# Layer 1 of a two-layer graph kernel: two runs turned, then the same two mixed, with row guards kept as constant columns

## The chip, the cores and the metric

The kernel runs on one core of a Trainium2 chip. Its time is the device time of one execution in microseconds, the median of several runs. The core has five engines with a queue each: TensorE (PE, its weight loads PEld), VectorE (DVE), ScalarE (ACT), GpSimd (POOL), and SyncE (SP), which here issues the DMAs.

## The reference, cut to what matters

There are 8192 nodes with 128 features and an adjacency matrix. Layer 0 takes the maximum over a node's neighbours. Layer 1 is a graph attention layer, and the change lies in it alone:

```python
h = input @ W
e = leaky_relu((h[:M] @ a_src)[:, None] + (h @ a_dst)[None, :], negative_slope=0.2)
valid = (adj[:M] > 0) & (h.sum(axis=1) != 0)[None, :]
att = softmax(where(valid, e, NEG), axis=1)
L = valid.sum(axis=1)
top = att.max(axis=1)
attention = where(att >= 1e-4, att, 0.0) * L[:, None]
attention = where((top > 1e-4)[:, None], attention, 0.0)
h1 = elu(h[:M] + attention @ h)
x = layernorm(x + h1)          # after either layer
```

## The kernel before, in words

Layer 1 starts at about 4620 us. It goes through 64 row tiles of 128 nodes. For a tile, `wts[:, par]` holds 128 x 8192 weights in fp32, in 4 pieces of 2048 columns; two tiles share the two halves of the buffer by parity `par`. Each piece passes through these steps.

- VectorE `open_columns` (L1077; L1082 for piece 3) makes the leaky scores. For piece 3, ScalarE's `bend` (L575) goes before it. `close_columns` (L1092) subtracts the penalty of missing edges and keeps the row maximum of the piece.
- ScalarE `count` (L581) counts by the sign and writes its scrap into the penalty buffer of the piece, `exps` (L588) takes the exponential with the row's shift and sums.
- VectorE's row steps (L1113 to L1134) make the threshold and the factor of a row. `threshold` (L1141) sets small weights to zero, a pass for each piece.
- TensorE `turn` (L821) transposes 8 blocks of 128 columns into PSUM: a run, j = 0 to 7, two runs a piece. ScalarE `take_turned` (L595) copies the run to `wT`, and `mix` (L829) multiplies the 8 blocks with `hid` and adds up in PSUM. In the loop turning j stands ahead of mixing j - 2.
- `finish` (L1151 to L1175, seven steps, ScalarE's `elu` in L600 between the second and third) adds the residual, centres the row and sums its squares.

The engines work in a software pipeline written out by hand. In the period t, `dve_period` and `act_period` handle the thresholds and the turning of tile t - 1, the last piece and the exponentials of tile t, the first three pieces of tile t + 1, and the finish of tile t - 2. Each engine executes its list strictly in order, and semaphores with running numbers stand between them: `turned` (a piece of `wts` may be overwritten), `turned_out` and `mixed` (PSUM and `wT`), `thr_done`, `exp_done`, `shift_ready`, `counted`, `fin_step`. `carry` is a bare semaphore increment that takes one of two waits of an instruction.

SP loads each piece's penalties from DRAM into one of three buffers (`load_pen`, L363) once the counts named by `counts_in` are through. Pieces 1 and 3 share a buffer.

TensorE, PSUM and `wT` of two runs are shared by all tiles; SP's list of loads runs in the order of pieces 0 to 3.

Of the kernel before, what the change touches and what calls it, by code (L numbers as in the profile page):

```python
# [35 lines left out]
def resnorm_graph_kernel(nc, x, adj, W, a, out):  # L36
# [22 lines left out]
    with ctx:  # L59
# [73 lines left out]
        wT = sb1("wT", [P, 2, WIDE], F32)  # L133
        dmax4 = sb1("dmax4", [P, 2, PIECES], F32)
        cnt4 = sb1("cnt4", [P, 2, PIECES], F32)
        sum4 = sb1("sum4", [P, 2, PIECES], F32)
        col = sb1("col", [P, 2, 12], F32)
# [3 lines left out]
        t_q = x_all[:, NBLK - 1, :]  # L141
        mean = sb1("mean", [P, 2], F32)
        var_all = sb1("var_all", [P, NT], F32)
# [80 lines left out]
        dmax_ready = sem("dmax_ready")  # L224
        shift_ready = sem("shift_ready")
        exp_done = sem("exp_done")
# [13 lines left out]

        THR_STEPS = 8
        FIN = 7
        QT = NT // 4
# [176 lines left out]
        def _(act):  # L420
# [157 lines left out]
            def count(t, par, k):  # L578

                act.wait_ge(logit_ready, PIECES * t + k + 1)  # L580
                act.activation(pen[:, pen_of[k], :], wts[:, par, k * PW:(k + 1) * PW], ACT.Sign, bias=half[:, 0:1],  # L581
                               accum_out=cnt4[:, par, k:k + 1]).then_inc(counted, 1)

            def exps(t, par, k):
                w = wts[:, par, k * PW:(k + 1) * PW]
                act.wait_ge(shift_ready, t + 1)
                act.wait_ge(counted, PIECES * t + k + 1 + COUNT_CREDIT)
                act.activation(w, w, ACT.Exp, bias=col[:, par, 2:3],  # L588
                               accum_out=sum4[:, par, k:k + 1]).then_inc(exp_done, 1)

# [64 lines left out]
        def _(pe):  # L655
# [177 lines left out]
            with pe.Fori(0, NT // 2) as i:  # L833
                for par in range(2):
                    t = 2 * i + par
                    for j in range(RUNS + 2):
                        if j < RUNS:
                            turn(t, par, j)
                        if j >= 2:
                            mix(t, par, j - 2)  # L840


        @block.vector
        def _(dve):
# [222 lines left out]
            dve.wait_ge(low_ready, 1)  # L1067

            def open_columns(t, par, k):

# [14 lines left out]
            def close_columns(t, par, k):  # L1085

                n = PIECES * t + k
                w = wts[:, par, k * PW:(k + 1) * PW]
                dve.wait_ge(leaky_ready, n + 1)
                dve.wait_ge(pen_in[pen_of[k]], (32 * t + 16 * (k // 2) if pen_of[k] == 1 else 16 * t) + 16)  # L1090
                carry(dve)
                dve.tensor_tensor_reduce(w, w, pen[:, pen_of[k], :], 1.0, FLOOR,  # L1092
                                         ALU.subtract, ALU.max, dmax4[:, par, k:k + 1]).then_inc(logit_ready, 1)
# [6 lines left out]
            def shift(t, par):  # L1100

                dve.wait_ge(dmax_ready, t + 1)
                dve.tensor_scalar(col[:, par, 2:3], col[:, par, 0:1], NO_LOGIT, -1.0, ALU.max, ALU.mult
                                  ).then_inc(shift_ready, 1)

            def row_step(t, n, par):
# [4 lines left out]
                if n == 1:  # L1111
                    dve.wait_ge(exp_done, PIECES * (t + 1))
                    dve.tensor_reduce(cl(3), sum4[:, par, :], AX_X, ALU.add).then_inc(thr_step, 1)  # L1113
                elif n == 2:
                    dve.wait_ge(thr_step, THR_STEPS * t + 1)
                    dve.tensor_scalar(cl(4), cl(3), TINY, THR, ALU.max, ALU.mult).then_inc(thr_step, 1)
                elif n == 3:
                    dve.wait_ge(thr_step, THR_STEPS * t + 2)
                    dve.tensor_scalar(cl(3), cl(3), TINY, None, ALU.max).then_inc(thr_step, 1)
                elif n == 4:  # L1120
                    dve.wait_ge(counted, PIECES * (t + 1) + COUNT_CREDIT)
                    dve.tensor_reduce(cl(7), cnt4[:, par, :], AX_X, ALU.add).then_inc(thr_step, 1)
                elif n == 5:
                    dve.wait_ge(thr_step, THR_STEPS * t + 3)
                    dve.reciprocal(cl(5), cl(3)).then_inc(thr_step, 1)
                elif n == 6:
                    dve.wait_ge(thr_step, THR_STEPS * t + 4)
                    dve.tensor_scalar(cl(9), cl(7), 0.5, 0.5 * N, ALU.mult, ALU.add).then_inc(thr_step, 1)
                elif n == 7:
                    dve.wait_ge(thr_step, THR_STEPS * t + 5)  # L1130
                    dve.scalar_tensor_tensor(cl(6), cl(5), THR, cl(5), ALU.is_gt, ALU.mult).then_inc(thr_step, 1)
                else:
                    dve.wait_ge(thr_step, THR_STEPS * t + 7)
                    dve.tensor_tensor(cl(8), cl(6), cl(9), ALU.mult).then_inc(thr_step, 1)  # L1134

# [7 lines left out]
            def finish(t, n, par):  # L1143
# [16 lines left out]
                elif n == 4:  # L1160
                    dve.wait_ge(fin_step, FIN * t + 4)
                    carry(dve)
                    dve.scalar_tensor_tensor(t_q, t_q, -1.0, x1, ALU.add, ALU.add,
                                             accum_out=mean[:, 0:1]).then_inc(fin_step, 1)
                elif n == 5:
                    dve.wait_ge(fin_step, FIN * t + 5)
                    dve.tensor_scalar(mean[:, 1:2], mean[:, 0:1], 1.0 / F, None, ALU.mult).then_inc(fin_step, 1)
                elif n == 6:
                    dve.wait_ge(fin_step, FIN * t + 6)
                    carry(dve)  # L1170
                    dve.tensor_scalar(x1, t_q, mean[:, 1:2], None, ALU.subtract).then_inc(fin_step, 1)
                else:
                    dve.wait_ge(fin_step, FIN * t + 7)
                    carry(dve)
# [3 lines left out]
            def dve_period(t, par, old, cur, new):  # L1178
# [8 lines left out]
                if old:  # L1187
                    for n in range(3, 7):
                        row_step(t - 1, n, prev)
                if cur:  # L1190
                    close_columns(t, par, 3)
                if old:
                    row_step(t - 1, 7, prev)
# [82 lines left out]
```

## Time and profile before

| | |
|---|---|
| median of 3 runs | 6652.46 us (6651.33 to 6658.04) |
| the profiled execution | 6652.77 us |
| its span, first to last instruction | 6651.0 us |
| busy, share of the span: PE, DVE, ACT | 87%, 91%, 74% |
| mean granted TensorE clock | 0.95 |

Layer 0 takes the first 4500 us, then comes a short stage for the first layer norm and the hidden matrix, and layer 1 has the last 2000 us. A share over the span mixes all three, so the rows further down are taken from layer 1. In a row of the timeline stand start, duration, engine, line, operation, output and inputs, and in brackets the idle time before it with what ended it. Matmuls and VectorE steps overlap their neighbours a little, so the distance between two starts is what an operation costs in a sequence, and it is somewhat less than its duration. The granted clock is 1.00 at 2.4 GHz and 0.50 at 1.2 GHz.

### The profile page before, as it was taken

The numbers are of one execution on the slowest core, as the hardware profiler recorded it, in microseconds if no ns is written. First come the engines' busy times: TensorE is split into PE (matmuls) and PEld (weight loads), VectorE is DVE, ScalarE is ACT, GpSimd is POOL, SyncE is SP. The second block draws the span as 40 slices with busy tenths as digits, with TensorE's granted clock in tenths as the row PEclk, the third lists the DMA queues.
The fourth block names the chain that finished last, engine by engine and source line by source line (L and its number), as shares of the span: only waits on it lengthen the run. The fifth ranks groups of instructions, "written<-read, shape, count | busy, mean of one in ns | idle before, by whom it ended". The sixth has DMA issues, their size and how long they took to land.

```text
span 6651.0 us, 124560 instructions
## 1 busy us (share of the span) xinstructions
PE 5777.4 (87%) x34535; PEld 3505.1 (53%) x34535; DVE 6073.3 (91%) x7121; ACT 4909.3 (74%) x7996; POOL 5.9 (0%) x35
## 2 busy tenths in 40 slices
PE   4999989999999999999999999995777777777777
PEld 2444434444444444444444444444777777777776
DVE  7999989999999999998999899996999999999997
ACT  6777767767777777776777677674888888888886
POOL 0000000000000000000000000000000000000000
PEclk9999999999999999999999999997888888888888
DMA  3333333333333333333333333332222221222222
GB/s 105 102 96 94 97 86 92 95 90 93 94 93 94 96 94 92 102 99 88 99 94 103 91 93 97 91 93 75 70 70 69 69 69 63 73 66 69 69 66 64
DMA packets 313712, 574.54 MB, mean 86 GB/s; under 512 B 35634, under 2 KB 169542, under 8 KB 312902
## 3 DMA queue, kind: packets, MB, share of 16 engines
q1 hardware_dynamic: 304244, 561.01, 29.8%
q8 instruction: 325, 5.32, 0.3%
q10 hardware_dynamic: 8658, 4.23, 0.3%
q14 instruction: 485, 3.97, 0.2%
HBM read 422.60 MB, written 141.43 MB: 85 GB/s over the span
## 4 chain that ended last, share of the span: by engine, by line
PE 65%; DVE 15%; issue 11%; ACT 5%; DVEq 2%; ACTq 0%; DMA 0%; SPq 0%
PE ps L683 43%; PE ps L829 10%; DVE best L918 6%; PE ps L821 6%; PE ps L666 3%; PE ps L675 3%; DVE best L935 3%; DVE wts L1141 2%; ACT wts L575 2%; ACT wT L595 2%; ACT pen L581 1%; DVEq L261 0%; DVE sel_all L907 0%; DVEq L984 0%; PE ps L782 0%
## 5 line engine op out<-in xcount | busy, mean ns | idle before, releaser
L683 PE MATMUL ps<-sel_all,parts 128*128 128x512 bf16 x15600 | 3778.1, 382 | 127.3 <-DVE best L918 100.6
L918 DVE TENSOR_TENSOR best<-best,ps 128x1024 f32<-128x1024 f32 x2048 | 2482.8, 1218 | 150.3 <-PE ps L683 126.2
L683 PEld LDWEIGHTS ps<-sel_all,parts 128*128 128x128 bf16 x15600 | 1462.4, 98 | 1808.3 <-DVE best L918 260.2
L448 ACT ACTIVATE code<-ps 128x512 bf16<-128x512 f32 x1050 | 623.8, 594 | 1103.7 <-PE ps L675 1005.4
L829 PE MATMUL ps<-hid,wT 128*128 128x128 f32 x8192 | 1086.6, 292 | 43.6 <-ACT wT L595 43.6
L829 PEld LDWEIGHTS ps<-hid,wT 128*128 128x128 f32 x8192 | 1048.8, 209 | 55.4 <-ACT wT L595 55.4
L821 PE MATMUL ps<-identf,wts 128*128 128x128 f32 x4096 | 580.6, 292 | 423.4 <-DVE wts L1141 423.4
L907 DVE TENSOR_SCALAR sel_all<-code,cap_k 128x2560 bf16<-128x2560 bf16 x833 | 735.2, 883 | 59.6 <-DVE best L935 42.9
L821 PEld LDWEIGHTS ps<-identf,wts 128*128 128x128 f32 x4096 | 505.5, 151 | 438.7 <-DVE wts L1141 388.0
L449 ACT ACTIVATE sel_all<-ps,edge 128x512 bf16<-128x512 f32 x1050 | 713.4, 679 | 0.0
L595 ACT ACTIVATE wT<-ps 128x1024 f32<-128x1024 f32 x512 | 518.3, 1028 | 255.9 <-PE ps L829 251.7
L443 ACT ACTIVATE adj_t<-ps 128x512 bf16<-128x512 bf16 x1050 | 614.2, 585 | 115.7 <-PE ps L666 114.8
L926 DVE TENSOR_TENSOR best<-best,ps 128x512 f32<-128x512 f32 x1024 | 699.3, 683 | 0.0
L436 ACT ACTIVATE pen_o<-adj_i,big 128x635 bf16<-128x635 int32 x844 | 693.7, 822 | 0.0
L431 ACT ACTIVATE adj_b<-adj_i 128x635 bf16<-128x635 int32 x844 | 615.5, 729 | 0.0
L1141 DVE SCALAR_TENSOR_TENSOR wts<-wts,col 128x2048 f32<-128x2048 f32 x256 | 600.7, 2347 | 2.3
L581 ACT ACTIVATE pen<-wts,half 128x2048 bf16<-128x2048 f32 x256 | 514.5, 2010 | 114.2 <-DVE dmax L1092 114.2
L1092 DVE CUSTOM_DVE_ANT_0 wts<-wts,pen 128x2048 f32<-128x2048 f32 x256 | 586.2, 2290 | 10.5 <-DVE wts L1077 1.5
L666 PEld LDWEIGHTS ps<-ident,adj_b 128*128 128x128 bf16 x4200 | 322.6, 99 | 363.4 <-issue 98.6
L588 ACT ACTIVATE wts<-wts,col 128x2048 f32<-128x2048 f32 x256 | 511.9, 2000 | 0.0
L666 PE MATMUL ps<-ident,adj_b 128*128 128x128 bf16 x4200 | 410.4, 221 | 104.5 <-issue 70.7
L1077 DVE SCALAR_TENSOR_TENSOR wts<-dcol,s_all,dlow 128x2048 f32<-128x2048 f32 x192 | 450.4, 2346 | 0.2 <-DVE dlow L1066 0.2
(136 smaller groups left out, 2754.9 us busy)
## 6 DMA issues: line engine op xcount, KB each, us to landing
adj_i<-in_adj SPq DMA_DIRECT2D x848, 317.5 KB, 3.3
pen_scratch<-pen_o SPq DMA_DIRECT2D x844, 158.8 KB, 3.3
pen<-pen_scratch SPq DMA_DIRECT2D x256, 512.0 KB, 4.4
m_x<-in_x SPq DMA_DIRECT2D x16, 256.0 KB, 3.7
dcol<-d_scratch SPq DMA_DIRECT2D x16, 256.0 KB, 3.3
out_x<-x_all SPq DMA_DIRECT2D x4, 1024.0 KB, 7.5
x_all<-in_x ACTq DMA_DIRECT2D x13, 280.0 KB, 4.3
counts<-code SPq DMA_DIRECT2D x209, 5.0 KB
```

Source lines behind the costliest of these rows:

```text
L436: act.activation(pen_o[:, t, :], adj_i[:, t, :], ACT.Relu, bias=big[:, 0:1], scale=-BIG).then_inc(pen_made, 1)
L448: act.activation(code[:, three_apart[g], q, :], ps_c[:, :], ACT.Copy).then_inc(code_ready, 1)
L449: act.activation(first[:, three_apart[g], q, :], ps_c[:, :], ACT.Relu, bias=edge[:, 0:1]).then_inc(first_ready, 1)
L595: act.activation(wT[:, j % 2, :], ps[:, 2 * ring[j]:2 * ring[j] + 2, :].rearrange("p a b -> p (a b)"), ACT.Copy).then_inc(turned_out, 1)
L666: last = pe.transpose(ps_t[:, h + t * P:h + (t + 1) * P], adj_b[:, two_apart[g], t, q, :], ident[:, :])
L683: last = pe.matmul(dst, parts[:, part, blk, :], picked, start=(part == 0), stop=(part == 2))
L821: last = pe.transpose(ps[:, 2 * ring[j] + i // 4, (i % 4) * P:(i % 4 + 1) * P], wts[:, par, b * P:(b + 1) * P], identf[:, :])
L829: last = pe.matmul(po[par], wT[:, j % 2, i * P:(i + 1) * P], hid[:, b, :], start=(b == 0), stop=(b == NT - 1))
L907: dve.tensor_scalar(sel[:, k - 1, :, :], code[:, three_apart[g], :, :], cap_k[:, k:k + 1], 128.0 - k, ALU.min, ALU.is_equal).then_inc(sel_ ...
L918: dve.tensor_tensor(acc, acc, got, ALU.max).then_inc(pair_kept[p], 1)
L926: dve.tensor_tensor(best[:, 4, :], best[:, 4, :], ps_g[:, 4, :], ALU.max).then_inc(solo_kept, 1)
L1141: dve.scalar_tensor_tensor(w, w, col[:, par, 4:5], w, ALU.is_ge, ALU.mult).then_inc(thr_done, 1)
```

## The change

TensorE turns the two runs of a piece and then mixes these two, piece by piece. On VectorE the last threshold pass stands before the opening of piece 1, the openings of pieces 1 and 2 before the penalty passes of pieces 1 and 2, and the third finish step earlier. The partial results of the rows get a fifth column that holds a constant guard (the least logit, the node count, a tiny sum), so that the steps which applied those guards are gone: row steps 8 to 6, no shift step; finish steps 7 to 6, since the division of the mean moves into the centring. On ScalarE the copies stand in pairs, the exponentials of pieces 2 and 3 behind the last copies, then the bend and the counts of pieces 1 and 2. Pieces 0 and 2 share a penalty buffer, piece 3 has its own, and the loads wait for other counts. The core of the diff, renamings left out:

```diff
-        THR_STEPS = 8
-        FIN = 7
+        THR_STEPS = 6
+        FIN = 6
-        pen_of = [0, 1, 2, 1]
-        counts_in = [1, 4, 3, 6]
+        pen_of = [0, 1, 0, 2]
+        counts_in = [3, 2, 5, 4]
@@ act_period
                     exps(t, par, 0)
                 if old:
                     take_turned(t - 1, 2)
-                if cur:
-                    exps(t, par, 1)
-                if old:
                     take_turned(t - 1, 3)
                 if old >= 2:
                     elu(t - 2)
                 if cur:
-                    exps(t, par, 2)
+                    exps(t, par, 1)
                 if old:
                     take_turned(t - 1, 4)
+                    take_turned(t - 1, 5)
                 if new:
                     count(t + 1, 1 - par, 0)
                 if old:
-                    take_turned(t - 1, 5)
+                    take_turned(t - 1, 6)
+                    take_turned(t - 1, 7)
                 if cur:
+                    exps(t, par, 2)
                     exps(t, par, 3)
-                if old:
-                    take_turned(t - 1, 6)
-                if new:
-                    count(t + 1, 1 - par, 1)
-                if old:
-                    take_turned(t - 1, 7)
                 if new:
                     bend(t + 1, 1 - par)
+                    count(t + 1, 1 - par, 1)
                     count(t + 1, 1 - par, 2)
@@ tensor
-                    for j in range(RUNS + 2):
-                        if j < RUNS:
+                    for k in range(PIECES):
+                        for j in range(HALF * k, HALF * (k + 1)):
                             turn(t, par, j)
-                        if j >= 2:
-                            mix(t, par, j - 2)
+                        for j in range(HALF * k, HALF * (k + 1)):
+                            mix(t, par, j)
@@ vector
+            dve.memset(dmax5[:, :, PIECES:PIECES + 1], NO_LOGIT).then_inc(guarded, 1)
+            dve.memset(cnt5[:, :, PIECES:PIECES + 1], float(N)).then_inc(guarded, 1)
+            dve.memset(sum5[:, :, PIECES:PIECES + 1], TINY).then_inc(guarded, 1)
-                dve.tensor_reduce(col[:, par, 0:1], dmax4[:, par, :], AX_X, ALU.max).then_inc(dmax_ready, 1)
+                dve.tensor_reduce(col[:, par, 2:3], dmax5[:, par, :], AX_X, ALU.max, negate=True).then_inc(dmax_ready, 1)
-                    dve.tensor_scalar(cl(3), cl(3), TINY, None, ALU.max).then_inc(thr_step, 1)
-                    dve.tensor_scalar(cl(9), cl(7), 0.5, 0.5 * N, ALU.mult, ALU.add).then_inc(thr_step, 1)
-                    dve.tensor_tensor(cl(8), cl(6), cl(9), ALU.mult).then_inc(thr_step, 1)
+                    dve.scalar_tensor_tensor(cl(8), cl(6), 0.5, cl(7), ALU.mult, ALU.mult).then_inc(thr_step, 1)
-                    dve.tensor_scalar(mean[:, 1:2], mean[:, 0:1], 1.0 / F, None, ALU.mult).then_inc(fin_step, 1)
-                    dve.tensor_scalar(x1, t_q, mean[:, 1:2], None, ALU.subtract).then_inc(fin_step, 1)
+                    dve.scalar_tensor_tensor(x1, total[:, 0:1].broadcast_to([P, F]), -1.0 / F, t_q, ALU.mult, ALU.add
+                                             ).then_inc(fin_step, 1)
@@ dve_period
                 if cur:
                     row_max(t, par)
                 if old:
-                    row_step(t - 1, 8, prev)
-                if cur:
-                    shift(t, par)
+                    row_step(t - 1, 6, prev)
...
                 if new:
                     close_columns(t + 1, prev, 0)
-                    open_columns(t + 1, prev, 1)
                 if out_of:
                     finish(t - 2, 3, par)
                 if old:
                     threshold(t - 1, prev, 3)
+                if new:
+                    open_columns(t + 1, prev, 1)
                 if out_of:
                     finish(t - 2, 4, par)
                 if new:
-                    close_columns(t + 1, prev, 1)
+                    open_columns(t + 1, prev, 2)
                 if out_of:
                     finish(t - 2, 5, par)
                 if new:
-                    open_columns(t + 1, prev, 2)
+                    close_columns(t + 1, prev, 1)
                 if out_of:
                     finish(t - 2, 6, par)
                 if new:
                     close_columns(t + 1, prev, 2)
-                if out_of:
-                    finish(t - 2, 7, par)
```

## Rows read from the trace of the kernel before

**Rows 1.** Waits, 5200 to 6500: engine, line, awaited: total us, times, longest.

```profile
PE ps L821 <- DVE wts L1141: 256.1, 43, 6.0
ACT wT L595 <- PE ps L829: 163.1, 43, 3.8
```

**Rows 2.** All starts of the first row step, L1113, over the whole execution.

```profile
L1113 DVE TENSOR_REDUCE col<-sum x64: 150/153/156, 4669.4 to 6600.9; 128x1 f32<-128x4 f32 x64
```

**Rows 3.** Timeline of VectorE, one period of layer 1: start, us, line, operation.

```profile
5805.30 0.15 DVE L1113 TENSOR_REDUCE col<-sum 128x1 f32<-128x4 f32 x1
5805.67 2.35 DVE L1141 SCALAR_TENSOR_TENSOR wts<-wts,col 128x2048 f32<-128x2048 f32 x1
5808.94 2.29 DVE L1082 SCALAR_TENSOR_TENSOR wts<-dcol,wts 128x2048 f32<-128x2048 f32 x1 [0.92 <-ACT wts L575]
5811.15 0.15 DVE L1119 TENSOR_SCALAR col<-col 128x1 f32<-128x1 f32 x1
...
5811.71 2.29 DVE L1092 CUSTOM_DVE_ANT_0 wts<-wts,pen 128x2048 f32<-128x2048 f32 x1
...
5814.31 2.34 DVE L1141 SCALAR_TENSOR_TENSOR wts<-wts,col 128x2048 f32<-128x2048 f32 x1
...
5823.69 2.35 DVE L1077 SCALAR_TENSOR_TENSOR wts<-dcol,s_all,dlow 128x2048 f32<-128x2048 f32 x1
5826.07 0.29 DVE L1158 SCALAR_TENSOR_TENSOR x_all<-t_y,t_p 128x128 f32<-128x128 f32 x1
...
5830.97 0.15 DVE L1167 TENSOR_SCALAR mean<-mean 128x1 f32<-128x1 f32 x1
5831.03 2.34 DVE L1077 SCALAR_TENSOR_TENSOR wts<-dcol,s_all,dlow 128x2048 f32<-128x2048 f32 x1
5833.29 0.28 DVE L1171 TENSOR_SCALAR x_all<-x_all,mean 128x128 f32 x1
5833.59 2.29 DVE L1092 CUSTOM_DVE_ANT_0 wts<-wts,pen 128x2048 f32<-128x2048 f32 x1
...
5836.02 0.15 DVE L1113 TENSOR_REDUCE col<-sum 128x1 f32<-128x4 f32 x1
```

**Rows 4.** Timeline of TensorE's matmuls in the same period.

```profile
5816.71 1.97 PE L821 MATMUL ps<-identf,wts 128*128 128x128 f32 x8 [5.96 <-DVE wts L1141]
5818.47 3.42 PE L829 MATMUL ps<-hid,wT 128*128 128x128 f32 x16
5821.72 1.04 PE L821 MATMUL ps<-identf,wts 128*128 128x128 f32 x8
5822.60 1.95 PE L829 MATMUL ps<-hid,wT 128*128 128x128 f32 x16
5824.38 1.04 PE L821 MATMUL ps<-identf,wts 128*128 128x128 f32 x8
```

**Rows 5.** Windows: busy us by engine (PE, PEld, DVE, ACT, POOL), granted clock, DMA.

```profile
5815.00:5821.00 6.00, 4.29 (x20) 4.30 (x21) 6.00 (x5) 3.13 (x4) 0.00 (x0) 0.50 0.55 175
```

**Rows 6.** Timeline of ScalarE in the same period.

```profile
5805.86 1.03 ACT L595 ACTIVATE wT<-ps 128x1024 f32<-128x1024 f32 x1
5806.77 2.02 ACT L575 ACTIVATE wts<-dcol,s_all 128x2048 f32<-128x2048 f32 x1
...
5814.05 2.00 ACT L581 ACTIVATE pen<-wts,half 128x2048 bf16<-128x2048 f32 x1 [1.45 <-DVE dmax L1092]
...
5816.05 1.99 ACT L588 ACTIVATE wts<-wts,col 128x2048 f32<-128x2048 f32 x1
```

**Rows 7.** Timeline of TensorE, the first two runs of turnings of layer 1.

```profile
4672.23 3.67 PE L821 MATMUL ps<-identf,wts 128*128 128x128 f32 x16 [50.44 <-DVE wts L1141]
```

**Rows 8.** Penalty loads (L363) from 5200 to 6500: issue to landing.

```profile
DMA to landing us min/median/max: 3.8/4.4/5.4
```

**Rows 9.** Windows behind the first turnings, and over three runs of turnings in the tail.

```profile
4674.70:4678.00 3.30, 1.20 (x6) 0.80 (x4) 3.26 (x9) 2.42 (x3) 0.00 (x0) 0.50 0.19 73
6606.60:6610.00 3.40, 3.40 (x33) 3.40 (x32) 2.84 (x3) 1.94 (x2) 0.00 (x0) 1.00 0.00 0
```

More of the change, by code:

```diff
@@ L133, in resnorm_graph_kernel @@
         wT = sb1("wT", [P, 2, WIDE], F32)
-        dmax4 = sb1("dmax4", [P, 2, PIECES], F32)
-        cnt4 = sb1("cnt4", [P, 2, PIECES], F32)
-        sum4 = sb1("sum4", [P, 2, PIECES], F32)
+        dmax5 = sb1("dmax5", [P, 2, PIECES + 1], F32)
+        cnt5 = sb1("cnt5", [P, 2, PIECES + 1], F32)
+        sum5 = sb1("sum5", [P, 2, PIECES + 1], F32)
         col = sb1("col", [P, 2, 12], F32)
@@ L141, in resnorm_graph_kernel @@
         t_q = x_all[:, NBLK - 1, :]
-        mean = sb1("mean", [P, 2], F32)
+        total = sb1("total", [P, 1], F32)
         var_all = sb1("var_all", [P, NT], F32)
@@ L224, in resnorm_graph_kernel @@
         dmax_ready = sem("dmax_ready")
-        shift_ready = sem("shift_ready")
+        guarded = sem("guarded")
         exp_done = sem("exp_done")
@@ L581, in count @@
                 act.activation(pen[:, pen_of[k], :], wts[:, par, k * PW:(k + 1) * PW], ACT.Sign, bias=half[:, 0:1],
-                               accum_out=cnt4[:, par, k:k + 1]).then_inc(counted, 1)
+                               accum_out=cnt5[:, par, k:k + 1]).then_inc(counted, 1)
             def exps(t, par, k):
                 w = wts[:, par, k * PW:(k + 1) * PW]
-                act.wait_ge(shift_ready, t + 1)
+                act.wait_ge(dmax_ready, t + 1)
                 act.wait_ge(counted, PIECES * t + k + 1 + COUNT_CREDIT)
                 act.activation(w, w, ACT.Exp, bias=col[:, par, 2:3],
-                               accum_out=sum4[:, par, k:k + 1]).then_inc(exp_done, 1)
+                               accum_out=sum5[:, par, k:k + 1]).then_inc(exp_done, 1)
             def take_turned(t, j):
@@ L1112, in row_step @@
                     dve.wait_ge(exp_done, PIECES * (t + 1))
-                    dve.tensor_reduce(cl(3), sum4[:, par, :], AX_X, ALU.add).then_inc(thr_step, 1)
+                    dve.tensor_reduce(cl(3), sum5[:, par, :], AX_X, ALU.add).then_inc(thr_step, 1)
                 elif n == 2:
                     dve.wait_ge(thr_step, THR_STEPS * t + 1)
-                    dve.tensor_scalar(cl(4), cl(3), TINY, THR, ALU.max, ALU.mult).then_inc(thr_step, 1)
+                    dve.tensor_scalar(cl(4), cl(3), THR, None, ALU.mult).then_inc(thr_step, 1)
                 elif n == 3:
-                    dve.wait_ge(thr_step, THR_STEPS * t + 2)
-                    dve.tensor_scalar(cl(3), cl(3), TINY, None, ALU.max).then_inc(thr_step, 1)
+                    dve.wait_ge(counted, PIECES * (t + 1) + COUNT_CREDIT)
+                    dve.tensor_reduce(cl(7), cnt5[:, par, :], AX_X, ALU.add).then_inc(thr_step, 1)
                 elif n == 4:
-                    dve.wait_ge(counted, PIECES * (t + 1) + COUNT_CREDIT)
-                    dve.tensor_reduce(cl(7), cnt4[:, par, :], AX_X, ALU.add).then_inc(thr_step, 1)
+                    dve.wait_ge(thr_step, THR_STEPS * t + 1)
+                    dve.reciprocal(cl(5), cl(3)).then_inc(thr_step, 1)
                 elif n == 5:
-                    dve.wait_ge(thr_step, THR_STEPS * t + 3)
-                    dve.reciprocal(cl(5), cl(3)).then_inc(thr_step, 1)
-                elif n == 6:
                     dve.wait_ge(thr_step, THR_STEPS * t + 4)
-                    dve.tensor_scalar(cl(9), cl(7), 0.5, 0.5 * N, ALU.mult, ALU.add).then_inc(thr_step, 1)
-                elif n == 7:
-                    dve.wait_ge(thr_step, THR_STEPS * t + 5)
                     dve.scalar_tensor_tensor(cl(6), cl(5), THR, cl(5), ALU.is_gt, ALU.mult).then_inc(thr_step, 1)
                 else:
-                    dve.wait_ge(thr_step, THR_STEPS * t + 7)
-                    dve.tensor_tensor(cl(8), cl(6), cl(9), ALU.mult).then_inc(thr_step, 1)
+                    dve.wait_ge(thr_step, THR_STEPS * t + 5)
+                    dve.scalar_tensor_tensor(cl(8), cl(6), 0.5, cl(7), ALU.mult, ALU.mult).then_inc(thr_step, 1)
             def threshold(t, par, k):
@@ L1163, in finish @@
                     dve.scalar_tensor_tensor(t_q, t_q, -1.0, x1, ALU.add, ALU.add,
-                                             accum_out=mean[:, 0:1]).then_inc(fin_step, 1)
+                                             accum_out=total[:, :]).then_inc(fin_step, 1)
                 elif n == 5:
                     dve.wait_ge(fin_step, FIN * t + 5)
-                    dve.tensor_scalar(mean[:, 1:2], mean[:, 0:1], 1.0 / F, None, ALU.mult).then_inc(fin_step, 1)
-                elif n == 6:
+                    carry(dve)
+                    dve.scalar_tensor_tensor(x1, total[:, 0:1].broadcast_to([P, F]), -1.0 / F, t_q, ALU.mult, ALU.add
+                                             ).then_inc(fin_step, 1)
+                else:
                     dve.wait_ge(fin_step, FIN * t + 6)
-                    carry(dve)
-                    dve.tensor_scalar(x1, t_q, mean[:, 1:2], None, ALU.subtract).then_inc(fin_step, 1)
-                else:
-                    dve.wait_ge(fin_step, FIN * t + 7)
                     carry(dve)
@@ L1187, in dve_period @@
                 if old:
-                    for n in range(3, 7):
+                    for n in range(3, 5):
                         row_step(t - 1, n, prev)
@@ L1192, in dve_period @@
                 if old:
-                    row_step(t - 1, 7, prev)
+                    row_step(t - 1, 5, prev)
                 if cur:
```

9 lines of the change are left out of this document (3 added, 6 removed).

## The prediction

> **What bounds the kernel now.** I read the view of waits over a long stretch of layer 1 first, then one period of each engine in order of time. The waits [rows 1] show TensorE held 43 times, about 6 us each, by a threshold pass of VectorE (L1141), and ScalarE held 3.8 us each by a run of mixings (L829). Periods are counted on the first row step: L1113 starts 64 times, from 4669.4 to 6600.9 us [rows 2], 30.7 us apart. The reader is to see in VectorE's period [rows 3] that it has one idle place, 0.92 us before L1082, which waits for ScalarE's bend; the rest of the 30.72 us (5805.30 to 5836.02) is occupied. So VectorE is the floor, and a chain through the other two engines lies just above it. That chain: the second threshold pass, which starts at 5814.31 [rows 3]; the run of turnings at 5816.71 and of mixings at 5818.47, at 1.97 and 3.42 us against 1.04 and 1.95 later in the period [rows 4]; then the next copy, and ScalarE's remaining list down to the bend (L575). The granted clock there is 0.50 from 5815 to 5821 [rows 5], the 1.2 GHz level, after TensorE had idled 5.96 us [rows 4].
>
> **VectorE, part by part**, all on the path, per period. Zero is the start of row step 1.
> (1) The wait for the bend. First threshold pass to L1082 is 3.27 us, 5805.67 to 5808.94, where a pass alone takes 2.26 (5831.03 to 5833.29) [rows 3]. In the new list the bend follows the last exponential at once. By the ring below it is done 1.6 us into the next period, and VectorE asks at 2.63. The wait goes: 1.01 us. What is late next is VectorE itself, then the ring.
> (2) Row steps 3 and 6 go (guard and count). Four small steps and the start of the penalty pass take 5811.15 to 5811.71, 0.56 us [rows 3]. Two are left. The gain lies between 0.12 (two at the 0.06 by which L1167 delays its successor, 5830.97 to 5831.03) and 0.28 (half). I take 0.22, near the half, because the wait of the old step 6 goes too.
> (3) The shift goes, its guard now a fifth column: 0.07, by the row of L1167. The five-wide reductions stay at a small step.
> (4) The division of the mean goes: 0.06 [rows 3]. The replacing centring pass reads the sum as a broadcast column; I price it as L1171's 0.28 us, the nearest row of that shape, between 0.2 and 0.3.
> (5) The third finish step waited for the exponential on ScalarE: 5823.69 to 5826.07 is 2.38, 0.12 over a bare pass [rows 3]. It now stands a pass earlier, at 17.1, while ScalarE does that exponential at 13.4. Gain 0.12; if ScalarE came over 3.4 us late, the gain would become a loss.
> (6) A penalty pass behind a short step starts 0.30 after it (5833.29 to 5833.59 [rows 3]). There is one more such place: 0 to 0.09 lost.
> Sum: 30.72 - 1.01 - 0.22 - 0.07 - 0.06 - 0.12 + 0.06 = **29.3 us**, bounds 29.15 and 29.45.
> The Trainium skill, "VectorE: DVE Perf Modes", section "The DRAIN you can't avoid", says that the next operation doesn't start until the pipe is empty and that one should minimise their number. By that, each of the four removed steps would be worth its whole 0.15 us, and the period would be 29.0. The rows differ: L1077 starts 0.06 after L1167, inside its 0.15 [rows 3].
>
> **TensorE and ScalarE: the new ring.** It runs through all three engines and I add it up once, with full-clock rows. VectorE: step 1 at 0, the open pass of piece 3 at 2.63, its penalty pass at 5.2, and the count of piece 3 starts 2.34 after that (5811.71 to 5814.05 [rows 3, 6]), at 7.5. ScalarE: count 2.0 (5814.05 to 5816.05), exponential of piece 0 2.0, copy 2 at 11.5. A copy occupies 0.91 and its data are there after 1.03 [rows 6]. TensorE: a run of turnings 0.88 (1.04 to its end), of mixings 1.78 (5821.72, 5822.60, 5824.38 [rows 4]). Mixings 2 and 3 run from 12.6 to 16.15; turning 4 ends at 17.2; copy 4; mixings 4 and 5 from 18.3 to 21.9; turnings 6 and 7 end at 23.8; copy 7 at 23.85; exponentials 2 and 3 from 24.75 to 28.85. Row step 1 of the next period can then start at **28.9**, 0.4 us ahead of VectorE's own 29.3. Turning right ahead of mixing exposes one copy per piece on TensorE, but these copies lie inside this ring.
> The beginning of the period: the first pass is done at 2.72, so turnings 0 and 1 run from 2.77. Copy 0 stands behind the bend and two counts, 10.8 us after copy 7, at 5.35; mixings 0 and 1 run from 6.45 to 10.05 at full clock. Turning 2 ends at 11.1, and ScalarE wants it at 11.5. The two mixings that lay behind turning 2, and with it behind the second pass, now fill what was the 5.96 us wait. So they may come 0.4 + 0.4 = 0.8 us late before the period grows.
> **The clock** decides whether they do. TensorE ends mixing 7 at 27.7 and starts again at 32.05, idle 4.4 us instead of 5.96. Before, the level was low by 4.25 us after work ended (5815 [rows 4, 5]) and the next run at full length starts at 5821.72 [rows 4], 6.7 us after that. Put on the new order, this is 2.65 to 9.4: turnings 0 and 1 at low take 3.67 [rows 7] and end at 6.4, hidden behind copy 0; mixing 0 ends at 9.55 instead of 8.2, 1.3 late, less 0.8 of slack: period 29.8. If the level is back before mixing 0, it is 29.3. I take **29.5**.
>
> **Queues.** SP's four penalty loads per tile are reordered by the new counts, none added. The load for piece 2 now waits for the count of piece 0 (ready at 21.1), lands after 3.8 to 5.4 us, median 4.4 [rows 8], at 25.5, and its pass starts at 27.0: 1.5 us of cover. The load of piece 3 stands behind it on SP and is wanted at 34.5. Loads of pieces 0 and 1 go out at 5.7 and are wanted at 14.8 and 24.5. POOL has nothing here. The three guard fills run once, under 1 us.
>
> **Sum.** (30.72 - 29.5) x 62 full periods = 76 us. The ends: at the last tile copies are exposed (four times 0.4 us) and its exponentials stand later (1.3), less the idle time saved; the first tile's load of piece 2 comes later. I add 1.5, between 0 and 6. The profiled execution took 6652.77 us, span 6651.0; the median is 6652.46, so nothing is scaled. 6652.8 - 76 + 1.5 = **6578 us**.
>
> **Rivals.**
> *Slower: mixings 0 and 1 both at the low clock.* A run at low takes 3.25 (5818.47 to 5821.72 [rows 4]), so the pair ends at 12.95, 2.9 late; less 0.8, the period is 29.3 + 2.1 = 31.4, and 62 x 0.7 + 1.5 gives 6697. It decides the sign from the point where mixing 1 ends after 12.25. For it: after 3.67 us of turnings alone [rows 7] the level was still 0.50 [rows 9]. Against it: in the tail three runs of turnings on end stood at 1.00 [rows 9], so turnings did not make it fall. The Trainium skill, "TensorE: Matmul & The Clock Gate", section "Part 4: PE-mode transpose", says that the full clock "doesn't engage" for transpose-mode matmuls, which speaks for this rival: the pair of turnings would not bring the level back. The row of 4674.7 agrees, the tail's does not. Chance 0.12.
> *Half way: mixing 0 low and part of mixing 1.* Period 29.8 to 30.5, 6597 to 6640. Chance 0.14.
> *No change: the shared penalty buffer.* If the count of piece 0 comes over 1.5 us late on ScalarE, because TensorE is late with turnings 4 and 5, the load lands after 27.0 and VectorE stalls instead of at the bend. At 2.9 late and the median landing this is 1.4 more on 29.3, period 30.7: 6654. For it: only 1.5 us of cover; against it: it needs the lateness of the rival above. Chance 0.08.
> *That it doesn't do what it says* (turning 2 no longer waited for) I can't see from the lists: the order on TensorE is fixed.
>
> **How the numbers follow.** The forecast (period 29.15 to 29.8, 6557 to 6597) has 0.66. With the half way case the range is 6552 to 6640, 8 in 10. Under 0.2% (13 us) a measurement of this kernel can't tell from no change. Faster 0.80 (0.66 + 0.14), same 0.08, slower 0.12.
>
> **What would show it.** Right: starts of the first row step 29.3 to 29.8 apart; no idle place ahead of the bend's reader; TensorE's longest wait about 4.4 us, still for a threshold pass, now the first; mixings 0 and 1 ahead of the second pass's end or just behind it. Wrong: mixings 0 and 1 both at 3.3 us; VectorE idle ahead of row step 1 by over 0.5 us, or ahead of the penalty pass of piece 2; the third finish step waiting for ScalarE.

## The result and the profile after

The changed kernel takes 6613.99 us in the median (6612.64 to 6615.12) against 6654.56 us (6651.33 to 6658.04) of the kernel before beside it: a ratio of 0.994, 95% interval 0.9928 to 0.9953. It is faster by 40.6 us; the forecast was 6578 us, a gain of 75. The time lies inside the range, in the part that it had for the rival "half way" (6597 to 6640), and outside the forecast's own (6557 to 6597). The profiled execution took 6614.27 us, its span is 6612.5.

The parts of the page that answer to the table of before: busy time and the granted clock in 40 slices (layer 1 is the last twelve).

```profile
PE 5781.2 (87%) x34060; PEld 3486.4 (53%) x34535; DVE 6040.9 (91%) x6868; ACT 4915.7 (74%) x7996; POOL 5.9 (0%) x35
...
PEclk9999999999999999999999999998799999999898
```

The waits of the changed kernel from 5200 to 6500 (engine, line, awaited: total us, times, longest) answer to [rows 1].

```profile
ACT wT L595 <- PE ps L816: 195.3, 114, 2.0
...
PE ps L816 <- DVE wts L1129: 166.8, 43, 3.9
...
DVE col L1107 <- ACT wts L588: 27.9, 33, 1.3
DVE wts L1092 <- DMA pen<-pen_scratch: 5.3, 9, 0.6
```

Line numbers shift a little with every edit; row step 1, L1113 before, is L1107 here. The opening of piece 3 (L1082) no longer waits for the bend (L575). In one period, row step 1 at 5811.60:

```profile
5811.46 1.99 ACT L575 ACTIVATE wts<-dcol,s_all 128x2048 f32<-128x2048 f32 x1
5814.25 2.28 DVE L1082 SCALAR_TENSOR_TENSOR wts<-dcol,wts 128x2048 f32<-128x2048 f32 x1
```

TensorE's wait for a threshold pass is 3.9 us where it was 6.0. In its place VectorE now waits ahead of row step 1 (L1107) for the last exponential on ScalarE (L588), in 33 of 43 periods.

The starts of row step 1, six in a row, answer to [rows 2] (timeline of VectorE: start, us, and in brackets the idle time before):

```profile
5751.92 0.16 DVE L1107 TENSOR_REDUCE col<-sum 128x1 f32<-128x5 f32 x1 [0.72 <-ACT wts L588]
5782.24 0.16 DVE L1107 TENSOR_REDUCE col<-sum 128x1 f32<-128x5 f32 x1 [1.14 <-ACT wts L588]
5811.60 0.16 DVE L1107 TENSOR_REDUCE col<-sum 128x1 f32<-128x5 f32 x1
5842.77 0.16 DVE L1107 TENSOR_REDUCE col<-sum 128x1 f32<-128x5 f32 x1 [1.33 <-ACT wts L588]
5872.12 0.16 DVE L1107 TENSOR_REDUCE col<-sum 128x1 f32<-128x5 f32 x1
5902.10 0.16 DVE L1107 TENSOR_REDUCE col<-sum 128x1 f32<-128x5 f32 x1 [0.80 <-ACT wts L588]
```

The distances are 30.32, 29.36, 31.17, 29.35 and 29.98 us, and this group of five repeats through layer 1. Over the 62 full periods the mean is 30.02 against 30.71 before: 42.6 us less. The first row step comes 2.2 us later (4671.6 against 4669.4 [rows 2]), and from the 63rd row step to the end it is 79.6 us against 77.7. 42.6 - 2.2 - 1.9 = 38.5, the difference of the spans (6651.0 and 6612.5).

TensorE in the period of 31.17 and, after the "...", in the next, of 29.35 (timeline, start and us first; x16 is two runs of turnings, x32 two of mixings):

```profile
5814.47 2.84 PE L816 MATMUL ps<-identf,wts 128*128 128x128 f32 x16 [3.88 <-DVE wts L1129]
5818.39 5.64 PE L824 MATMUL ps<-hid,wT 128*128 128x128 f32 x32 [1.08 <-ACT wT L595]
5823.87 1.91 PE L816 MATMUL ps<-identf,wts 128*128 128x128 f32 x16
...
5845.63 3.27 PE L816 MATMUL ps<-identf,wts 128*128 128x128 f32 x16 [3.88 <-DVE wts L1129]
5849.55 3.84 PE L824 MATMUL ps<-hid,wT 128*128 128x128 f32 x32 [0.65 <-ACT wT L595]
5853.23 1.91 PE L816 MATMUL ps<-identf,wts 128*128 128x128 f32 x16
5855.45 3.84 PE L824 MATMUL ps<-hid,wT 128*128 128x128 f32 x32 [0.32 <-ACT wT L595]
5859.13 1.91 PE L816 MATMUL ps<-identf,wts 128*128 128x128 f32 x16
```

And the windows of the same two periods (length, busy us by engine, granted clock, DMA share, GB/s):

```profile
5815.50:5822.10 6.60, 5.52 (x26) 5.12 (x25) 6.52 (x11) 6.60 (x7) 0.00 (x0) 0.50 0.46 152
5822.30:5846.00 23.70, 18.85 (x163) 17.96 (x162) 21.73 (x22) 18.11 (x19) 0.00 (x0) 1.00 0.13 44
5846.20:5849.40 3.20, 2.70 (x13) 2.30 (x11) 3.06 (x4) 3.20 (x6) 0.00 (x0) 0.50 0.00 0
5849.60:5872.00 22.40, 20.55 (x176) 19.64 (x176) 22.40 (x25) 18.62 (x21) 0.00 (x0) 1.00 0.29 94
```

Mixings 0 and 1 begin 6.8 us after row step 1 in both (5818.39 - 5811.60, 5849.55 - 5842.77). In the first period the clock stands at 0.50, the 1.2 GHz level, until 5822.1; the pair of mixings takes 5.64 us, and turnings 2 and 3 follow 12.27 after row step 1. In the second the level is back at 5849.6, as the mixings begin; they take 3.84, and turnings 2 and 3 follow after 10.46. The two delays are 1.81 us apart, and so are the two periods (31.17 - 29.35 = 1.82). **A late pair of mixings goes into the period one to one.** The five periods of the group, with the stretch of the level 0.50 in each, counted from its row step 1:

| period, us | low from | to | loss against 29.36 |
|---|---|---|---|
| 29.36 | 2.41 | 5.8 | 0 |
| 31.16 | 3.77 | 10.6 | 1.80 |
| 29.36 | 3.32 | 6.7 | 0 |
| 29.97 | 1.27 | 8.1 | 0.61 |
| 30.33 | 2.02 | 8.85 | 0.97 |

What ends before the mixings begin (6.8) costs nothing; beyond that the loss is about half of what the stretch reaches past 6.8 (1.3, 2.05 and 3.8 us): a pair of mixings that took 3.84 at 1.00 took 5.64 with the clock at 0.50 for 3.8 of them. The mean loss is 0.68 us a period, 42 us of the kernel's time.

### The profile page after: what moved, and what is told of

Its sections match the earlier page's. It is cut to its first block, busy times and chain, and to the rows that moved or that the text cites. A ratio compares the mean times of both kernels' runs of the same rounds, so it can differ in the third digit from the quotient of the medians.

```text
span 6612.5 us, 123622 instructions
## 1 busy us (share of the span) xinstructions
PE 5781.2 (87%) x34060; PEld 3486.4 (53%) x34535; DVE 6040.9 (91%) x6868; ACT 4915.7 (74%) x7996; POOL 5.9 (0%) x35
## 4 chain that ended last, share of the span: by engine, by line
PE 63%; DVE 13%; ACT 11%; issue 10%; DVEq 2%; ACTq 1%; DMA 0%; SPq 0%; another core or an unknown queue 0%
PE ps L678 43%; PE ps L824 10%; DVE best L913 6%; ACT wts L588 4%; PE ps L816 3%; ACT wT L595 3%; PE ps L661 3%; PE ps L670 3%; DVE best L930 3%; ACT pen L581 3%; ACT wts L575 1%; DVE wts L1082 0%; DVEq L261 0%; DVE sel_all L902 0%; DVEq L979 0%
## 5 line engine op out<-in xcount | busy, mean ns | idle before, releaser
L678 PE MATMUL ps<-sel_all,parts 128*128 128x512 bf16 x15136 | 3685.1, 382 | 157.1 <-DVE best L913 100.8
L824 PE MATMUL ps<-hid,wT 128*128 128x128 f32 x8192 | 1025.6, 285 | 94.8 <-ACT wT L595 94.8
L824 PEld LDWEIGHTS ps<-hid,wT 128*128 128x128 f32 x8192 | 977.0, 199 | 163.4 <-ACT wT L595 163.4
L595 ACT ACTIVATE wT<-ps 128x1024 f32<-128x1024 f32 x512 | 496.0, 1020 | 299.4 <-PE ps L816 299.4
L816 PEld LDWEIGHTS ps<-identf,wts 128*128 128x128 f32 x4096 | 534.0, 158 | 308.3 <-issue 308.3
L588 ACT ACTIVATE wts<-wts,col 128x2048 f32<-128x2048 f32 x256 | 510.9, 2000 | 0.0
```

The source lines that it names most:

```text
L588: act.activation(w, w, ACT.Exp, bias=col[:, par, 2:3], accum_out=sum5[:, par, k:k + 1]).then_inc(exp_done, 1)
L595: act.activation(wT[:, j % 2, :], ps[:, 2 * ring[j]:2 * ring[j] + 2, :].rearrange("p a b -> p (a b)"), ACT.Copy).then_inc(turned_out, 1)
L678: last = pe.matmul(dst, parts[:, part, blk, :], picked, start=(part == 0), stop=(part == 2))
L816: last = pe.transpose(ps[:, 2 * ring[j] + i // 4, (i % 4) * P:(i % 4 + 1) * P], wts[:, par, b * P:(b + 1) * P], identf[:, :])
L824: last = pe.matmul(po[par], wT[:, j % 2, i * P:(i + 1) * P], hid[:, b, :], start=(b == 0), stop=(b == NT - 1))
```

## The experiments

Theory A: the part of the gain that is missing went to TensorE's clock, low while mixings 0 and 1 run. Against it: the new lists are too long at any clock, because of ScalarE's order or because of the shared penalty buffer. Apart from that, parts of the change were put into the kernel before or taken back from the changed one; VectorE's order of passes was never moved by itself. Times are medians with their extremes, ratios are against the kernel before with their 95% intervals; a kernel without an interval has one execution.

**The clock, with idle turnings.** The changed kernel, with 24 idle turnings ahead of turnings 0 and 1, where TensorE waited 3.88 us. They turn a constant into a place of PSUM that turning 0 overwrites:

```diff
 def turn(t, par, j):
-    pe.wait_ge(thr_done, PIECES * t + j // HALF + 1)
     pe.wait_ge(turned_out, RUNS * t + j - back[j] + 3)
+    if j == 0:
+        for i in range(24):
+            pe.transpose(ps[:, 2 * ring[j], 0:P], identf[:, :], identf[:, :])
+    pe.wait_ge(thr_done, PIECES * t + j // HALF + 1)
```

> The changed kernel, and TensorE makes 24 idle turnings of a constant block (about 2.6 us at full clock) in its wait ahead of the first turning of each tile, so that the idle stretch there shrinks from about 4 us to about 1.3. Theory A (the low clock makes mixings 0 and 1 late, and the ring through the three engines has next to no slack): the granted clock stays at 1.00 in layer 1, every period is VectorE's own 29.36 us instead of 30.04 on the mean, and the time falls by 62 x 0.68 = 42 us to about 6572. Theory B (the ring with a copy exposed per piece is too long by itself, the clock is incidental): VectorE still waits ahead of the first row step, time 6605 to 6614. Theory C (turnings do not keep the level up): clock rows as in the changed kernel, time 6614 or more.

Measured: 6653.23 us (6650.60 to 6656.02), ratio 1.0001 (0.9991 to 1.001). The clock did not stay up. TensorE at the start of one period (row step 1 at 5803.13), then windows over that period's low stretch and behind it, to the next:

```profile
5801.95 2.78 PE L815 MATMUL ps<-identf 128*128 128x128 f32 x24
5805.92 1.96 PE L819 MATMUL ps<-identf,wts 128*128 128x128 f32 x16 [1.19 <-DVE wts L1132]
5809.92 5.46 PE L827 MATMUL ps<-hid,wT 128*128 128x128 f32 x32 [2.04 <-ACT wT L595]
```
```profile
5810.30:5813.50 3.20, 3.20 (x17) 3.20 (x17) 3.20 (x8) 3.20 (x4) 0.00 (x0) 0.50 0.91 297
5813.70:5840.80 27.10, 23.03 (x199) 21.84 (x198) 25.29 (x25) 21.70 (x24) 0.00 (x0) 1.00 0.12 39
```

Of 3.88 us idle 1.19 are left, yet 2.04 stand behind turnings 0 and 1, where TensorE waits for their copies; then the level falls, 0.3 us after the mixings had begun, and stays low for 3.4 us. The period is 30.99 where that occurs, in five of six, and 29.36 where it doesn't, 30.67 in the mean. So the expectation of a clock at 1.00 missed, but the price of a low clock on these mixings showed again: 5.46 us for the pair, 1.63 us in the period. The second gap had to be filled too:

```diff
+def idle_turns(t, j, n):
+    pe.wait_ge(turned_out, RUNS * t + j - back[j] + 3)
+    for i in range(n):
+        pe.transpose(ps[:, 2 * ring[j], 0:P], identf[:, :], identf[:, :])
 def turn(t, par, j):
+    if j == 0:
+        idle_turns(t, 0, 24)
...
+        if k == 0:
+            idle_turns(t, 2, 14)
         for j in range(HALF * k, HALF * (k + 1)):
             mix(t, par, j)
```

> As the run with one gap kept busy, and TensorE makes 14 more idle turnings (about 1.5 us) in its second wait, between turning 1 and mixing 0 (2.04 us there). With one gap busy the low clock did not go but came later, 6.8 to 7.9 us into the period, just as mixings 0 and 1 ran; periods with it took 30.99 us, those without 29.36. Theory A (the low clock in the first mixings is all that the changed kernel loses): no low stretch in layer 1, all periods 29.36, time 6612.5 - 42 + 1.5 = about 6572 (6568 to 6580). Theory B (TensorE's added work or the exposed copies hold the ring): periods at 29.8 or more with the clock at 1.00, time 6600 or more.

Measured: 6573.23 us (6570.85 to 6574.21), ratio 0.9881 (0.9865 to 0.9898), period 29.37 without a cycle. TensorE around the second gap, VectorE's one wait from 5200 to 6500, and the clock over some 47 periods of this kernel:

```profile
5819.19 1.69 PE L814 MATMUL ps<-identf 128*128 128x128 f32 x14
5821.39 3.84 PE L831 MATMUL ps<-hid,wT 128*128 128x128 f32 x32 [0.51 <-ACT wT L595]
```
```profile
DVE col L1116 <- ACT wts L588: 4.1, 22, 0.2
```
```profile
5000.00:6400.00 1400.00, 1274.07 (x10975) 1217.45 (x10974) 1384.35 (x1478) 1218.51 (x1240) 0.00 (x0) 1.00 0.22 72
```

The added turnings do none of the kernel's work; the level is 1.00, and the kernel is 40.8 us faster than the changed one. VectorE still waits, up to 0.2 us, for the last exponential ahead of row step 1 (L1116 here), so 29.37 is the ring, not VectorE's list. That bears A out: the low clock costs the change 41 us, 0.65 a period.

The kernel before, with 40 such turnings ahead of turning 2 (`if j == 2`), where it waited 5.96 us [rows 4]:

> The kernel before, and TensorE makes 40 idle turnings of a constant block (about 4.4 us) in its 5.96 us wait ahead of turning 2. Theory A: turning 2 and mixing 0 run at the full clock, the chain to the bend is up to 2.4 us shorter, the 0.92 us wait of VectorE for the bend goes and the period falls from 30.72 to VectorE's own 29.6 to 29.8: about 6592 (6585 to 6600). So most of what the change gains would be had from the clock alone. Theory B (the order of the mixings holds the chain, not the clock): period 30.4 to 30.72, time 6635 to 6655.

Measured: 6586.47 us (6582.57 to 6588.24), ratio 0.9901 (0.9885 to 0.9918), period 29.60. Same timeline and window of this kernel:

```profile
5828.27 1.97 PE L824 MATMUL ps<-identf,wts 128*128 128x128 f32 x16 [1.01 <-DVE wts L1144]
5830.07 4.53 PE L820 MATMUL ps<-identf 128*128 128x128 f32 x40
```
```profile
5000.00:6400.00 1400.00, 1243.79 (x10973) 1214.59 (x10971) 1389.82 (x1659) 1213.27 (x1229) 0.00 (x0) 1.00 0.22 71
```

(The 1.01 in the first row is TensorE's own wait ahead of turnings 0 and 1.) VectorE's old wait for the bend, 1.01 us as well, was a cost of the clock: with no list changed it goes when the clock stays up.

**One part alone.** TensorE's new order in the kernel before:

```diff
-for j in range(RUNS + 2):
-    if j < RUNS:
-        turn(t, par, j)
-    if j >= 2:
-        mix(t, par, j - 2)
+for k in range(PIECES):
+    for j in range(HALF * k, HALF * (k + 1)):
+        turn(t, par, j)
+    for j in range(HALF * k, HALF * (k + 1)):
+        mix(t, par, j)
```

> The kernel before with TensorE's new order alone (turn two runs, mix two runs); ScalarE, VectorE and the loads as before. Theory A: copy 2 no longer waits behind mixing 0 and the second pass, the bend comes about 1.9 us earlier than before at full clock, and VectorE's own 29.7 us is the floor; the low clock moves into mixings 0 and 1 and takes some of it back: period 29.7 to 30.3, time 6590 to 6628. Theory B (each part is worth nothing without ScalarE's new order, since copies and exponentials alternate): period 30.7 or more, time 6650 or more.

Measured: 6583.36 us (6578.68 to 6583.88), ratio 0.9895 (0.9879 to 0.9912). Its period on TensorE, in part; two starts of VectorE's L1082, one period apart and neither with an idle time; and the clock:

```profile
5806.10 1.97 PE L821 MATMUL ps<-identf,wts 128*128 128x128 f32 x16 [1.42 <-DVE wts L1141]
...
5811.38 2.05 PE L829 MATMUL ps<-hid,wT 128*128 128x128 f32 x16 [0.84 <-ACT wT L595]
```
```profile
5798.35 2.28 DVE L1082 SCALAR_TENSOR_TENSOR wts<-dcol,wts 128x2048 f32<-128x2048 f32 x1
...
5827.94 2.28 DVE L1082 SCALAR_TENSOR_TENSOR wts<-dcol,wts 128x2048 f32<-128x2048 f32 x1
```
```profile
5000.00:6400.00 1400.00, 1114.80 (x9085) 1025.02 (x9082) 1389.82 (x1659) 1214.84 (x1231) 0.00 (x0) 1.00 0.22 71
```

This one edit gives 70 us, more than the whole change. The low clock that was expected in mixings 0 and 1 (6590 to 6628) did not come. TensorE still has much idle time, but in gaps of 0.3 to 1.4 us, as ScalarE's old list has single copies between exponentials and counts; the clock was 1.00 through layer 1. The period is 29.59: 30.72 less the wait for the bend (1.01) and the third finish step's (0.12) is 29.59. Both went with ScalarE's and VectorE's lists as they were.

The guards and dropped small steps (five-wide tables, `negate=True`, row steps 8 to 6, finish steps 7 to 6) in the kernel before, without and with TensorE's new order:

```diff
-dve.tensor_scalar(cl(3), cl(3), TINY, None, ALU.max).then_inc(thr_step, 1)
...
-dve.tensor_scalar(mean[:, 1:2], mean[:, 0:1], 1.0 / F, None, ALU.mult).then_inc(fin_step, 1)
+dve.memset(dmax5[:, :, PIECES:PIECES + 1], NO_LOGIT).then_inc(guarded, 1)
```

> The kernel before with the guards as constants and the dropped small steps alone; all orders and buffers as before. The chain of before passes through the old row steps 3 and 6 and no other dropped step. If the chain simply adds up, the period falls by 0.2 to 0.3 us, to 30.45, and the time by 13 to 18 us, to 6636 to 6641. If the place of the low clock ties the period of before (its low stretches all began 9.4 us into the period and the period was 30.72 in all of them), it stays at 30.72 and the time at 6652 to 6655.

Measured: 6652.34 us (6648.28 to 6655.45), ratio 1.000 (0.9991 to 1.001). The cheaper list of VectorE brought nothing, and the trace shows why. Row step 1, the opening of piece 3, the third finish step and the next row step 1; then TensorE in the same period, from the second threshold pass on:

```profile
6108.74 0.15 DVE L1112 TENSOR_REDUCE col<-sum 128x1 f32<-128x5 f32 x1
...
6112.44 2.29 DVE L1087 SCALAR_TENSOR_TENSOR wts<-dcol,wts 128x2048 f32<-128x2048 f32 x1 [0.97 <-ACT wts L575]
...
6129.58 0.29 DVE L1151 SCALAR_TENSOR_TENSOR x_all<-t_y,t_p 128x128 f32<-128x128 f32 x1 [0.31 <-ACT t_p L600]
...
6139.47 0.15 DVE L1112 TENSOR_REDUCE col<-sum 128x1 f32<-128x5 f32 x1
```
```profile
6119.93 1.97 PE L821 MATMUL ps<-identf,wts 128*128 128x128 f32 x8 [5.68 <-DVE wts L1134]
6121.69 3.62 PE L829 MATMUL ps<-hid,wT 128*128 128x128 f32 x16
6125.10 1.40 PE L821 MATMUL ps<-identf,wts 128*128 128x128 f32 x8
```

The period is 30.73 again, the wait for the bend is 0.97, and the third finish step waits 0.31 us for ScalarE's exponential, where it had lost 0.12. The turning behind the first mixing takes 1.40 where it took 1.04 [rows 4]: the low stretch reaches further into the work. Early in layer 1 of this kernel the period is 30.47 and the stretch begins 9.29 us after row step 1; both grow until they stand at 30.72 and 10.27. What VectorE saves comes back as waits behind a later low stretch.

> The kernel before with two parts of the change: TensorE's order, and the guards as constants with the dropped small steps. ScalarE's list, the order of VectorE's passes and the penalty buffers are those of before. With TensorE's order alone VectorE never waited and the period was 29.60 us, clock 1.00. Theory A: VectorE is the floor, and the dropped steps come off it in full, 0.22 + 0.07 + 0.06 with up to 0.09 back: 29.3 us, 18 us less than TensorE's order alone, 6563 to 6570. Theory B (a shorter period brings the low clock back): periods uneven, 6580 to 6615.

Measured: **6557.45 us (6553.88 to 6558.69), ratio 0.9855 (0.9839 to 0.9871)**, the fastest here, 57 us under the changed kernel and somewhat under what was expected. Two row steps 1, and the clock:

```profile
5808.82 0.15 DVE L1112 TENSOR_REDUCE col<-sum 128x1 f32<-128x5 f32 x1
...
5838.08 0.15 DVE L1112 TENSOR_REDUCE col<-sum 128x1 f32<-128x5 f32 x1
```
```profile
5000.00:6400.00 1400.00, 1128.13 (x9192) 1037.27 (x9191) 1389.24 (x1482) 1230.72 (x1246) 0.00 (x0) 1.00 0.23 72
```

The period is 29.26, VectorE without a wait: 0.34 less than 29.60. With the clock up, the small steps are worth what VectorE's list says. 0.34 x 62 is 21 of the 26 us between the two kernels. Of the profiled executions' 24.6 us, 3.4 lie ahead of the first row step, where they hardly differ (in the kernels here it stands between 4666.6 and 4672.1).

**One part taken back.** The changed kernel with ScalarE's old list (single copies, the bend behind the last of them; the `if` lines left out):

```diff
 take_turned(t - 1, 2)
+exps(t, par, 1)
 take_turned(t - 1, 3)
 elu(t - 2)
-exps(t, par, 1)
+exps(t, par, 2)
 take_turned(t - 1, 4)
-take_turned(t - 1, 5)
 count(t + 1, 1 - par, 0)
-take_turned(t - 1, 6)
-take_turned(t - 1, 7)
-exps(t, par, 2)
+take_turned(t - 1, 5)
 exps(t, par, 3)
-bend(t + 1, 1 - par)
+take_turned(t - 1, 6)
 count(t + 1, 1 - par, 1)
+take_turned(t - 1, 7)
+bend(t + 1, 1 - par)
 count(t + 1, 1 - par, 2)
```

> The changed kernel with ScalarE's list of before: copies stand one by one between the exponentials and counts. Theory A (ScalarE's new list, which moves copies 0 and 1 behind the bend and two counts and so leaves TensorE idle at the start of a period, is what brings the low clock): no or rare low stretches at mixings 0 and 1, period 29.3 to 29.6, time 6565 to 6590. Against it: the count of piece 1 now waits on ScalarE for VectorE's later penalty pass of piece 1, 26.8 us into the period, ahead of the last copy, so the bend may be late and TensorE idle there. Theory B (the order of VectorE's passes is the cause): period 29.8 to 30.7, time 6600 to 6655.

Measured: 6561.84 us (6559.59 to 6567.89), ratio 0.9866 (0.9849 to 0.9882), period 29.22. TensorE around the first turnings of a tile (row step 1 stands at 5840.84), and the clock:

```profile
5841.58 2.05 PE L829 MATMUL ps<-hid,wT 128*128 128x128 f32 x16 [1.24 <-ACT wT L595]
5843.70 1.96 PE L821 MATMUL ps<-identf,wts 128*128 128x128 f32 x16
```
```profile
5000.00:6400.00 1400.00, 1129.40 (x9203) 1038.58 (x9202) 1391.24 (x1486) 1230.99 (x1245) 0.00 (x0) 1.00 0.22 72
```

The last mixing of a tile here runs up to the next tile's first turnings. In the new list it ends about 3.9 us ahead of them, as exponentials 2 and 3 stand behind all copies. So ScalarE's new list is the part that loses: 52 us. The kernel left here differs from the fastest one only in VectorE's order of passes and in the buffers, and takes 4 us more: these two brought no gain.

The changed kernel with the old buffers of the penalties (the wait in `close_columns` that goes with them left out):

```diff
-pen_of = [0, 1, 0, 2]
-counts_in = [3, 2, 5, 4]
+pen_of = [0, 1, 2, 1]
+counts_in = [1, 4, 3, 6]
```

> The changed kernel with the penalty buffers of before: pieces 1 and 3 share one, and the loads wait for the counts as before. The count of piece 1 now runs on ScalarE behind the bend, so the load of piece 3 can go out only about 3.6 us into the period and lands 4.4 us later, at 8.0, where VectorE wants it at 5.1 (5.2 with the low clock's delays left out). Theory A (the shared buffer of pieces 0 and 2 is a condition of the new order, and costs nothing itself): VectorE waits about 2.9 us for the load of piece 3 in each period, period 32 to 33, time 6740 to 6800. Theory B (loads have cover either way): 6605 to 6620.

Measured: 6761.78 us, a mean period of 32.43. Its waits, 5200 to 6500, columns as above:

```profile
DVE wts L1092 <- DMA pen<-pen_scratch: 126.7, 40, 3.3
```

That is up to 3.3 us a period, against 0.6 in the changed kernel. The sharing of pieces 0 and 2 is a condition of the new order, not a cost.

The changed kernel with TensorE's old loop (the diff of the new order, reversed):

> The changed kernel with TensorE's order of before (turning j ahead of mixing j - 2). By the ring, copies 2 to 7 then wait each for a mixing two runs back, and the exponentials of pieces 2 and 3 stand behind the last of them: step 1 of the next period at 33 to 34 us, time 6750 to 6850. If ScalarE's and VectorE's new lists carried the gain by themselves, it would be 6600 to 6620.

Measured: 6868.4 us, period 34.1, a little over the 33 to 34 and 6850 expected. Its longest wait on ScalarE and on VectorE:

```profile
ACT wT L595 <- PE ps L824: 320.1, 152, 3.9
...
DVE x_all L1146 <- ACT t_p L600: 97.0, 38, 2.6
```

From 5200 to 6500, ScalarE's new list, copies in pairs, waits 320 us for mixings that the old loop puts behind a later turning. ScalarE's list needs TensorE's; TensorE's does not need ScalarE's.

## Why the prediction was right and wrong

**VectorE's floor: right.** 29.3 (29.15 to 29.45) was the sum; the runs in which VectorE never waits have 29.22 (new lists) and 29.26 (old lists). Term by term, from 29.60 to 29.26: the row steps between L1082 and the penalty pass gave 0.19 (2.76 to 2.57 us; 0.22 in the sum), the shift 0.08 (0.07), the mean's division 0.07 (0.06), the replaced centring pass nothing. The prediction also gave what followed from the Trainium skill, "VectorE: DVE Perf Modes", section "The DRAIN you can't avoid": an estimate of 0.60 for four steps of 0.15 us that each wait for an empty pipe. The same section adds that a next operation that isn't held back starts earlier. The runs bear out the addition and not the estimate: 0.34, as the rows did.

**The bend and the third finish step: right, but the new places weren't needed.** Both waits went as forecast: in the changed kernel the bend ends 1.85 us after row step 1 (1.6 in the sum) and VectorE asks at 2.65 (2.63), in the longest period of the group. Yet TensorE's order alone removes both waits, and so does a full clock alone. The rows held the reason: the chain that ended in the bend began with a turning and a mixing at 0.50 [rows 4, 5]. The prediction read it as a chain to be reordered, and didn't ask what it would be at full clock.

**The ring: 0.5 us short.** It was put at 28.9; with the clock up it is 29.36. Mixings 2 and 3 start 12.68 us after row step 1 (12.6 in the sum), and from there to the next row step 1 it is 16.67 (16.3): a pair of mixings takes 3.68 to the next turning (5855.45 to 5859.13), not 3.56, twice; from turnings to mixings it is 2.24 (5859.13 to 5861.37), not 2.15; from turnings 6 and 7 to exponential 2 it is 2.98 (5865.04 to 5868.02), not 2.85. Hand-overs that were each put a tenth too low ate the 0.4 us by which the ring was to lie under the floor.

**The slack of mixings 0 and 1: 0.8 was nearly nothing.** It was the sum of two slacks of 0.4, of the ring and of turning 2. The first was not there. Of the second some 0.3 went as the mixings start at 6.8, not 6.45, behind a copy 0 that comes later by as much. So 1.81 us of lateness came out as 1.82.

**The clock: the term that was too small.** The prediction carried the low stretch of before over, 2.65 to 9.4 after row step 1, as one place for all periods, and took 0.2 us for it. The mechanism and its place are right: turnings 0 and 1 at low, hidden behind copy 0, then mixing 0 late. The stretch ends between 5.8 and 10.6, in a cycle of five periods, and costs 0.68 in the mean. Two of five periods went as the forecast had them, two as "half way" has them, one nearly as the slower rival (31.16 where 31.4 was worked out). That their mean lies inside the range is in part luck: no part of the prediction lets the stretch move from one period to the next. A stretch to 9.4 at the true slack would have been, by an estimate from the table above, about 1.3 us of loss; it ends sooner in four of five. Why it begins where it does, and why five periods make a cycle, stays open.

**Sum.** (30.02 - 29.5) x 62 = 32 us of the 36 between 6578 and 6614; the ends were 4.1, not 1.5. Of the 0.52, 0.06 is the ring over 29.3 and 0.46 the clock. With the clock up the changed kernel takes 6573.

**Rivals.** The shared buffer cost 5.3 us in 43 periods: not a rival. "Slower" gave the price of a pair at low in full (2.9 late; 1.81 measured in the worst period, the level coming back under way). For it the prediction quoted the Trainium skill, "TensorE: Matmul & The Clock Gate", section "Part 4: PE-mode transpose", by which the full clock "doesn't engage" in transposes. The runs disagree: in the two periods of 29.36 the level was back 5.8 and 6.7 us after row step 1, ahead of the mixings at 6.8, when TensorE had run nothing but turnings since its idle time; and with idle turnings in the gaps it was 1.00 through layer 1.

**What did show it.** "Idle ahead of row step 1 by over 0.5 us" was named as a mark of being wrong; it stands in the trace at 0.7 to 1.3, in the three longer periods of five.

## What to carry to other kernels

Before reordering a chain, ask of each row in it at which clock it ran: a chain at 0.50 may need only that its idle time be cut into pieces. Two slacks that were added up from a dozen rows are no slack until the sum has been held against a whole period that is known. And of a change with several parts, look for the part that gains alone; here one loop and the small steps gave 96 us, and the list that came with them took 52 back.

## What the runs showed of the hardware

TensorE's granted level can keep step with a loop. Before, the first full period's fall came 10.9 us after row step 1, and all 61 others at 9.4; each lasted 6.83 us. With a list of VectorE that is 0.34 us cheaper at full clock, the falls moved to 10.27 and the period settled at the same 30.72. In the changed kernel the level goes in a cycle of five periods, with stretches of 3.41 and 6.83 us.

How the idle time lies mattered more than its sum. Where TensorE's loop was all that was changed, it was busy for 1114.80 of 1400 us, idle for about 6.0 a period, and the clock was 1.00. The changed kernel is busy for longer, in part because the same work takes longer at 0.50, idles 5.1 to 5.9 a period, and has 0.91:

```profile
5000.00:6400.00 1400.00, 1147.27 (x8934) 1088.47 (x8935) 1353.37 (x1445) 1193.96 (x1214) 0.00 (x0) 0.91 0.22 70
```

In these kernels the level fell where TensorE's longest gap in a period was 2.04 us (there in five periods of six) or from 3.88 to 5.96, and didn't where it was 1.4 or less; it came back with turnings alone as well as with mixings.
